# Unread matmuls in the first preparation and rows 0 to 8, and two sets of banks for the projections

### What is the reference?

```python
def _L0_attn_a_ref(x, Wq, bq, Wk, bk, Wv, bv, Wo, bo):
    q = (x @ Wq + bq).reshape(B, T, H, D).transpose(0, 2, 1, 3)
    k, v = x @ Wk + bk, x @ Wv + bv
    q, k = apply_rope(q), apply_rope(k)
    att = jnp.einsum('bhqd,bkd->bhqk', q, k) / jnp.sqrt(jnp.float32(D))
    att = jax.nn.softmax(jnp.where(causal[None, None], att, -jnp.inf), axis=-1)
    out = jnp.einsum('bhqk,bkd->bhqd', att, v).transpose(0, 2, 1, 3).reshape(B, T, C)
    return out @ Wo + bo

def _L0_ffn_ref(hidden_states, sim_matrix, gates, q_proj, k_proj, v_proj, o_proj):
    rw = _gating(hidden_states, sim_matrix, gates).reshape(b, t, E)      # 16 weights a token
    q = jnp.einsum('btc,ech,bte->bth', hidden_states, q_proj, rw)        # k and v in the same way
    scores = jnp.where(causal[None], jnp.einsum('bqh,bkh->bqk', q, k) * scale, -jnp.inf)
    ao = jnp.einsum('bqk,bkh->bqh', jax.nn.softmax(scores, axis=-1), v)
    return jnp.einsum('bth,ehc,bte->btc', ao, o_proj, rw)

x = x + _L0_attn_a_ref(_layernorm(x), ...)
x = x + _L0_ffn_ref(_layernorm(x), ...)
x = x + _L0_attn_b_ref(_layernorm(x), ...)    # gates, t = ..., s = lam * s + u over time, projection
x = x + _L0_ffn_ref(_layernorm(x), ...)
```

### What does the change do?

Two parts. TensorE gets matmuls whose result nobody reads: 16 before the first weights are waited for, 2, 4, 12 and 12 after steps 2, 3, 4 and 9 of the first preparation, 6 after the queries of row 0 are transposed and 6 after its scores for the maxima, all into bank 6; and in rows 0, 1, 2, 3, 4, 6 and 8 one ahead of every second unit of scores for the maxima, into the bank that this unit then overwrites. The groups of the projections no longer use banks 3, 4 and 5 each time but banks 0 to 2 and 3 to 5 in turn.

```diff
+WARM_START, WARM_PREP, WARM_MAX, WARM_ROWS = 16, (0, 0, 2, 4, 12, 0, 0, 0, 0, 12), 6, 7
...
+        def qkv_bank(layer, g, which):
+            return bank(nth(layer, g) % 2 * 3 + which)
...
             def copy_qkv(layer, g):
 
                 act.wait_ge(xs_used, xs_n(layer, g, E - 1) + 1)
-                act.activation(fqT[:, GN * g:GN * g + GN], bank(3), ACT.Copy).then_inc(fqkv_copied, 1)
-                act.activation(fkT[:, GN * g:GN * g + GN], bank(4), ACT.Copy).then_inc(fqkv_copied, 1)
-                act.activation(fvT[:, :], bank(5), ACT.Copy).then_inc(fqkv_copied, 1)
+                act.activation(fqT[:, GN * g:GN * g + GN], qkv_bank(layer, g, 0), ACT.Copy).then_inc(fqkv_copied, 1)
+                act.activation(fkT[:, GN * g:GN * g + GN], qkv_bank(layer, g, 1), ACT.Copy).then_inc(fqkv_copied, 1)
+                act.activation(fvT[:, :], qkv_bank(layer, g, 2), ACT.Copy).then_inc(fqkv_copied, 1)
...
                 if n >= MX_RING:
                     pe.wait_ge(mx_free, n - MX_RING + 1)
+                if AT[i] < WARM_ROWS and r == 0:
+                    pe.matmul(mx_bank(n), ident_2[lo:lo + HALF, 0, :],
+                              ident_2[lo:lo + HALF, 0, :].rearrange("p (o k) -> p o k", o=1)
+                              .broadcast_to([HALF, HB, P]), start=True, stop=True, skip_group_check=True)
                 for a in range(nj):
...
+            def keep_warm(n):
+
+                for _ in range(n):
+                    pe.matmul(bank(6), ident_b[:, :], ident_b[:, :].rearrange("p (o k) -> p o k", o=1)
+                              .broadcast_to([P, HB, P]), start=True, stop=True, skip_group_check=True)
+
             pe.wait_ge(consts, 1)
+            keep_warm(WARM_START)
             pe.wait_ge(a_loaded, 16 * 3)
             for step in range(PREP_STEPS):
                 prep(0, step)
+                keep_warm(WARM_PREP[step])
             q_transposes(0)
+            keep_warm(WARM_MAX)
             pe.wait_ge(consts, 2)
             pe.wait_ge(halves_copied, 2 * HALVES)
             pe.wait_ge(halves_moved, 16 * 2 * HALVES)
             for u in range(len(max_units(0))):
                 max_scores(0, u)
+            keep_warm(WARM_MAX)
             shift_rows(0)
...
-                for at, (w, b) in enumerate(zip("qkv", (3, 4, 5))):
-                    if e == 0 and n > 0:
-                        pe.wait_ge(fqkv_copied, 3 * (n - 1) + at + 1)
+                for at, w in enumerate("qkv"):
+                    b = qkv_bank(layer, g, at)
+                    if e == 0 and n > 1:
+                        pe.wait_ge(fqkv_copied, 3 * (n - 2) + at + 1)
                     for a, c in ((HI, HI), (HI, LO), (LO, HI)):
-                        last = pe.matmul(bank(b), fw[w][:, a, e, :], xs_halves[:, k % XS_HALVES_RING, c, :],
+                        last = pe.matmul(b, fw[w][:, a, e, :], xs_halves[:, k % XS_HALVES_RING, c, :],
                                          start=e == 0 and a == c, stop=e == E - 1 and a == LO)
                 last.then_inc(xs_used, 1)
```

### Where does the old version spend its time?

One profiled execution on the slowest core, in us unless ns is written; L12 is line 12 of the kernel. 1 busy time (PEld: TensorE's weight loads), 2 busy tenths in 40 slices (PEclk: granted clock), 3 DMA queues, 4 the chain that ended last, 5 costly groups with the idle time before them and its releaser, 6 DMA issues.

```text
span 1213.7 us, 17415 instructions
## 1 busy us (share of the span) xinstructions
PE 1059.7 (87%) x5970; PEld 602.1 (50%) x5970; DVE 812.1 (67%) x2063; ACT 625.0 (51%) x1274; POOL 207.2 (17%) x302
## 2 busy tenths in 40 slices
PE   3888888888999988978999988898879899889996
PEld 2532232222222222326777765655556677667764
DVE  5677779989988887726666455665576766455443
ACT  1354456566788877862333256545424333255544
POOL 3022123511000000001000033413130000043333
PEclk9997789989999999988999989999989999999999
DMA  4000001100001000002333100010012233000000
GB/s 132 1 1 1 1 2 35 36 2 2 1 1 53 1 1 2 1 16 90 123 122 121 36 1 1 1 54 1 2 52 89 104 123 121 18 1 10 9 9 10
DMA packets 18232, 42.06 MB, mean 35 GB/s; under 512 B 3008, under 2 KB 7664, under 8 KB 18144
## 3 DMA queue, kind: packets, MB, share of 16 engines
q1 hardware_dynamic: 16160, 39.98, 9.8%
q10 hardware_dynamic: 1696, 0.56, 0.2%
q0 software_dynamic: 288, 0.41, 0.2%
HBM read 39.57 MB, written 1.31 MB: 34 GB/s over the span
## 4 chain that ended last, share of the span: by engine, by line
PE 64%; DVE 21%; ACT 8%; issue 5%; POOL 2%; DMA 0%; ACTq 0%; POOLq 0%; DVEq 0%
PE psum L1184 21%; PE psum L1064 10%; DVE m_part L1424 9%; PE psum L1262 6%; PE psum L1045 6%; PE psum L1016 5%; PE psum L1217 4%; PE psum L967 4%; PE psum L1252 3%; DVE fm L1645 2%; ACT o_sb L908 2%; ACT probs L783 2%; DVE xn L1339 1%; PE psum L1023 1%; DVE stats L1326 1%
## 5 line engine op out<-in xcount | busy, mean ns | idle before, releaser
L1424 DVE TENSOR_REDUCE m_part<-psum 128x1 f32<-128x384 f32 (+4 forms) x620 | 346.8, 617 | 68.3 <-PE psum L1016 51.7
L783 ACT ACTIVATE probs<-psum 128x512 f32<-128x512 f32 x544 | 293.7, 602 | 147.2 <-PE psum L1045 116.6
L1016 PE MATMUL psum<-kT,after_q 56*128 56x128 bf16 (+3 forms) x832 | 194.3, 330 | 28.6 <-DVE m_part L1424 24.3
L1045 PE MATMUL psum<-after_q,kT 59*128 59x512 bf16 x544 | 176.4, 403 | 19.2 <-ACT probs L783 17.5
L884 ACT ACTIVATE xs_halves<-after_a 128x512 fp32r<-128x512 f32 x128 | 80.9, 632 | 158.5 <-DVE after_a L1539 85.6
L1064 PE MATMUL psum<-probs,v_ones 128*32 128x512 f32 x1088 | 155.2, 645 | 0.0
L1262 PE MATMUL psum<-w_expert_o,aoT 128*128 128x512 f32 x384 | 122.4, 434 | 23.2 <-ACT after_q L924 8.6
L1548 DVE TENSOR_TENSOR xs_halves<-after_a,xs_halves 128x512 fp32r<-128x512 f32 x128 | 89.1, 696 | 72.5 <-ACT xs_halves L884 72.5
L1184 PE MATMUL psum<-xs_halves,w_expert_q 128*128 128x512 f32 x384 | 116.6, 413 | 21.1 <-ACT xs_halves L884 16.5
L1045 PEld LDWEIGHTS psum<-after_q,kT 59*128 59x128 bf16 x544 | 42.0, 95 | 158.3 <-ACT probs L783 110.8
L681 POOL TENSOR_TENSOR qkv<-o_sb,v_ones 128x512 f32<-128x512 f32 x32 | 41.1, 1285 | 449.8 <-ACT v_ones L908 449.8
(11 more groups left out here) (215 smaller groups left out, 1200.1 us busy)
## 6 DMA issues: line engine op xcount, KB each, us to landing
rb<-rw_rows SPq DMA_DIRECT2D x43, 512.0 KB, 3.6
turn<-rw_rows SPq DMA_DIRECT2D x21, 512.0 KB, 3.7
X<-in_L_attn_a_x_dram SPq DMA_DIRECT2D x4, 256.0 KB, 6.5
out_dram<-X SPq DMA_DIRECT2D x4, 256.0 KB, 2.3
rw_rows<-rwT ACTq DMA_DIRECT2D x8, 32.0 KB, 1.6
sq_junk<-in_L_attn_b_W_U_dram POOLq DMA_DIRECT2D x1, 128.0 KB, 3.4
w_v<-in_L_attn_b_W_V_dram POOLq DMA_DIRECT2D x1, 128.0 KB, 6.0
w_qkv<-in_L_attn_a_Wq_dram ACTq DMA_DIRECT2D x1, 64.0 KB, 2.9
```

The costliest lines, as they stand in the source:

```text
L783: act.activation(probs[:, n % P_RING, :], st_bank(n), ACT.Exp, scale=SCALE_A).then_inc(probs_ready, 1)
L1016: last = pe.matmul(mx_bank(n)[:, w * a:w * a + w], qT[lo:lo + QK_ROWS, AT[i] % Q_RING, P * (j0 + a):P * (j0 + a) + P], kT[lo:lo + QK_ROWS, ...
L1045: last = pe.matmul(st_bank(n), kT[lo:lo + ST_ROWS, P * j:P * j + P], qT[lo:lo + ST_ROWS, AT[i] % Q_RING, w * x:w * x + w], start=True, sto ...
L1424: dve.tensor_reduce(m_part[:, j0:j0 + nj, r, piece], mx_bank(n)[:, 0:nj * nk * P].rearrange("p (a b) -> p a b", a=nj), AX_X, ALU.max).then ...
```

### How fast was the old version?

| | |
|---|---|
| median of three executions | 1214.9 us |
| profiled execution | 1215.51 us, span 1213.7 us |
| busy share of TensorE, VectorE, ScalarE, GpSimd | 87%, 67%, 51%, 17% |
| granted clock of TensorE over the span | 0.952 |
| share of the chain that ended last: TensorE, VectorE, ScalarE | 64%, 21%, 8% |
| stage A's attention with its maxima | up to about 540 us |
| first projection matmul | at 544.6 us |
| waits of the matmuls for the maxima (line 1016) up to 300 us for `m_part` | 19.7 us |

### Faster or slower?

Faster: a run takes 1.2% less time than it did.

The kernel after takes 1197.19 us, the median of five (1189.33 to 1199.29); the kernel before, beside it and earlier, 1214.42 us (five, 1209.07 to 1216.16). The ratio is 0.9877, with a 95% interval of 0.9841 to 0.9913. The profiled execution of after is the one of 1189.33 us, 8 us under that median, so what its trace shows adds up to more than the median's gain.

The account below looks back on a forecast made before the run. TensorE was taken as the limit in the projections; in stage A's attention it exchanges banks with VectorE's maxima and ScalarE's exponentials. Savings 9 + 3 + 4 = 16 us, less about 2 falling into waits, make 14: 1201 us, range 1190 to 1213.

Parts of the forecast that it names:

- the largest term: Stage A's attention, 90 to 160 us: unread matmuls hold TensorE's upper clock level, so the stretch becomes about 61 us, 9 saved.
- the second term: Attention, 20 to 60 us: about 20 us of matmuls on the chain shrink by 7, about 4 given back, 3 saved.
- The clock of 90 to 160 us: Stage A's attention: if unread matmuls hold the upper level, TensorE's work shrinks by 380/549; 9 us saved.
- The sum behind those 9 us: 90 to 160 us: 62.4 us of TensorE work shrink to about 43; some 46 unread matmuls add 14, so 57; stretch about 61.
- 20 to 60 us: Attention's start: chain matmuls shrink by 7 us at 380/586; 22 unread ones and VectorE's work give back about 4; 3 saved.
- The banks: Projections, at each change of group: a second set of banks saves most of 4.7 us of copy waits, say 4.
- The rival, that matmuls of 64 rows don't hold the level and 15 us are added: Rows of the attention: 68 unread matmuls cost 0.4 us each at the lower level, 4 us taken, 1226 us; slower 0.10.

### Why was the prediction right?

Forecast were 1201 us and a gain of 14; measured were 1197.19 us beside 1214.42, ratio 0.9877, and on another chip 1198.74 beside 1211.69, ratio 0.9898. The cause and the sum were right. That the terms came so close is in part luck: three figures in the largest term were off, partly against each other, and the second term was forecast on a clock that stays up, which it didn't.

The main cause is TensorE's clock in the first attention. With all unread matmuls and the old banks the kernel took 1203.61 us beside 1211.69, 0.66% less. The whole change, the new banks included, with each unread matmul cut from 512 columns to 8 took 1206.74 us beside 1209.39 (ratio 0.9942 to 1.0000, where the whole change has 0.9861 to 0.9936), no less than the banks alone gave (1206.40). So the gain comes from the array being kept at work, not from the instructions or their order. The second set of banks gives the rest.

All eight traces bear on the stretch between the last maxima of row 4 and row 8. VectorE is busy for 48 to 49 us of it in each:

| unread matmuls in the rows | the stretch, us | granted clock in it |
|---|---|---|
| none: the kernel before, the banks alone, the preparation's alone | 65.2, 61.3, 60.4 | 0.71, 0.78, 0.80 |
| 8 columns wide | 54.8 | 0.94 |
| 512 columns wide: the whole change twice | 57.0, 55.8 | 0.94, 0.97 |
| 512 columns wide, old banks: the rows' alone, all of them | 54.1, 54.1 | 1.00, 1.00 |

The trace with 8 columns is of a run of 1196.71 us, 10 us under that kernel's median, so its stretch isn't what most of its runs had.

Nine unread matmuls back to back at the upper level, in the preparation (start, duration of all, instruction):

```profile
4.74 2.11 PE L1162 MATMUL psum<-ident_b 128*128 128x512 bf16 x9
```

- **The clock of 90 to 160 us, 9 us forecast: the cause right, the size in part luck.** Between these maxima the whole change took 8.2 and 9.4 us less than the profiled execution of the kernel before, but only 4.3 and 5.5 less than the trace with the banks alone, which has no unread matmul either. The granted clock from 100 to 160 us is 1.00 where it was 0.60 to 0.80, and the same score matmul takes 382 ns instead of 549. With the unread matmuls of the rows alone the level holds there too, while those of the preparation alone leave it at 0.74 and 0.83 in 120 to 160 us. The Trainium skill, in "TensorE: Matmul & The Clock Gate", Part 1, says that throttled is the default state and activity releases it. The traces agree for the first rise: the first unread matmuls of the whole change start 0.43 us apart, from 4.7 us on 0.22, and with 8 columns the score matmuls in 20 to 60 us stayed at 585 ns.
- **The sum behind those 9 us.** It shrank 62.4 us of TensorE's work to 43 by the 549 ns of 100 to 140 us; the same matmul took 460 ns in 90 to 100 and 478 in 140 to 160, and by these it is about 46. It added 46 unread matmuls; 35 start between the last maxima of rows 4 and 8. And it took 0.3 us for each, 14 us in all: too high. Back to back, the nine above took 2.11 us with the last one's 0.38 us included, so 0.216 us apart. At the same granted clock of 0.94 the stretch took 57.0 us with 512 columns and 54.8 with 8, so the width of all 35 costs about 2 us. TensorE is no longer the limit there at the upper level; VectorE's 48 to 49 us, of at least 54, set a floor in any case, and that hid what the sum had wrong. The Trainium skill, in "TensorE: Matmul & The Clock Gate", section "Back-to-back issue gap", gives N/2.4 + 2.5 ns, 216 ns for 512 columns, and the trace agrees.
- **20 to 60 us, 3 us forecast on a level that stays up: wrong in course, its size not shown.** The forecast had the upper level from the first matmuls on. It did come early: the waits of the preparation took the unread matmuls without loss, and row 0's last maximum came 2.3 us sooner (24.25 us instead of 26.59). But the level then fell to 0.50 at 28 to 29 us in all four traces with these matmuls. In one trace of the whole change it stayed there for some 14 us, and in the other it was low in most of 39 to 57 us. The lead at row 4 was 6.0 us in the first and 2.2 in the second, and with all unread matmuls and the old banks, the same kernel up to there, row 4 came 0.9 us late. With the preparation's unread matmuls alone the first low stretch was 27 us long, and the kernel took 1203.11 us beside 1209.39.
- **The banks, 4 us forecast: right.** Six waits for the copy, 4.7 us in all, are in each of the four traces with one set of banks and in none of the four with two. From its first to its last matmul the first projection takes 145.3 to 149.5 us with one set and 142.2 to 145.0 with two, the second 160.6 to 162.0 and 158.5 to 160.0; the means of the two together differ by 4.8 us. The banks alone gave 1206.40 us beside 1209.39. The whole change took 1198.74 us and the same without the new banks 1203.61, but most of that difference isn't the banks' in the traces, which are 5.0 us apart before the first projection starts.
- **The rival, that matmuls of 64 rows don't hold the level and 15 us are added: refuted.** With the rows' unread matmuls alone the kernel took 1206.18 us beside 1209.39 (ratio 0.9934 to 0.9989), and its stretch between the maxima of rows 4 and 8 is at 1.00. Its price does show up to row 4, whose maximum came 4.7 us later than before, while the level was low.

Open is what decides a single execution. The kernel before took 1199.72 to 1216.24 us in 17 runs on the second chip, the whole change 1196.88 to 1199.71 in six. Two of those 17, with a mean clock of 0.970, were about as fast as the slowest of the change. Run by run the clock goes with the time: of the kernel before's 30 runs on the first chip, the six with a mean clock of 0.966 or more took 1199.70 to 1204.98 us, and of the 24 others only one took less than 1204. So the change mostly removes executions with long low stretches, but not in a way that one execution shows: the kernel with 8 columns stayed at 1.00 from 100 to 140 us in its trace by itself. Why it did is open.

### What carries over to other kernels?

Where one shape of matmul takes 549 ns in one stretch and 380 in another, as here, the clock is the cause, and unread matmuls can buy it back. Here those of 512 columns did and those of 8 didn't, and they stood in TensorE's own waits or where VectorE sets the pace. Price them by their spacing at the upper level (0.216 us here), and less where another engine sets the pace (about 2 us for 35). They are dear while the level is low: there they start 0.43 us apart, and those of the rows alone put row 4 back by 4.7 us. A second set of accumulator banks gives what the waits for the copy say (4.7 us here, 4.8 in the lengths of the projections), no more. Judge such a change by medians of many runs and by several traces: the stretch of rows 4 to 8 took 65.2, 61.3 and 60.4 us in three traces without unread matmuls in the rows.

### What did the runs show of the hardware that wasn't expected?

- The granted clock column says 1.00 in the kernel before from 20 to 60 us, while its score matmuls take 586 ns, as long as at the lower level; only the durations show it. So the mean clock can't be compared between kernels that differ at the start: the change has 0.956 to 0.959 in the six runs, the kernel before up to 0.970.
- An early rise isn't kept: after the unread matmuls of the preparation the level fell at 28 to 29 us in all four traces, in a stretch (25 to 30 us) in which TensorE was busy 2.1 to 2.5 us of 5. It came back 3 to 27 us later and in two of the four fell again at about 39 us, although TensorE was busy over 90% of the time in parts of these low stretches.
- Busy time is no measure of work here: in 100 to 120 us TensorE was busy 18.55 us before and 18.59 after, with 96 and 141 matmuls.
